# Softplus as one ScalarE function in a fused macaron block, with longer rings and a new order

**Profiler page.** The page is one execution under the profiler, slowest core; times in us unless marked ns, Lnnn a source line. Parts: engine busy times, 40 slices in busy tenths (PEclk is TensorE's granted clock), DMA queues, the critical chain, the costliest instruction groups (busy, mean ns, idle before and its releaser), DMA issues.

```text
span 835.1 us, 14030 instructions
## 1 busy us (share of the span) xinstructions
PE 656.1 (79%) x4946; PEld 538.0 (64%) x4946; DVE 678.4 (81%) x1089; ACT 555.2 (66%) x1165; POOL 662.1 (79%) x517
## 2 busy tenths in 40 slices
PE   4698595278879898888889889889889887147688
PEld 4486484166768676776678667767678766136567
DVE  4952799789978997898969996998789896899721
ACT  5662755866796768765895678676976597366141
POOL 0351498999899989989899989998999989699211
PEclk9898798779999999999999998999999999669889
DMA  9400269767865978396848795697839682897400
GB/s 362 134 1 8 95 153 204 175 136 158 187 153 125 204 170 185 65 214 134 188 104 185 152 192 138 137 192 167 189 83 216 146 183 71 186 197 147 89 1 26
DMA packets 42726, 122.12 MB, mean 146 GB/s; under 512 B 5920, under 2 KB 14880, under 8 KB 42656
## 3 DMA queue, kind: packets, MB, share of 16 engines
q0 software_dynamic: 19152, 69.74, 43.8%
q1 hardware_dynamic: 23504, 51.49, 20.5%
HBM read 47.03 MB, written 4.46 MB: 62 GB/s over the span
## 4 chain that ended last, share of the span: by engine, by line
POOL 32%; PE 22%; DVE 17%; ACT 12%; issue 12%; DMA 4%; DVEq 0%; POOLq 0%; ACTq 0%
PE work L428 15%; POOL shared L1215 13%; DVE states L988 10%; POOL hid_lo L1199 7%; POOL shared L1228 6%; PE stat L428 6%; DMA shared<-shared 4%; DVE shared L999 3%; ACT decay L787 2%; PE decay L428 1%; POOL shared L316 1%; DVE q L1033 1%; ACT q L805 1%; ACT tanh L725 1%; POOL sp_t L310 1%
## 5 line engine op out<-in xcount | busy, mean ns | idle before, releaser
L428 PE MATMUL work<-x_hi,q 128*128 128x256 f16 x1408 | 327.0, 281 | 41.0 <-DVE hid L954 22.7
L1215 POOL TENSOR_TENSOR shared<-shared,b_row 128x1024 f32<-128x1024 f32 x127 | 351.0, 2780 | 5.4 <-DVE states L988 4.6
L428 PE MATMUL work<-x_lo,q 128*128 128x256 f16 x1408 | 326.2, 281 | 0.0
L988 DVE TENSOR_TENSOR_SCAN states<-decay,last_state,shared 128x256 f32<-128x256 f32 x448 | 302.4, 737 | 8.4 <-ACT decay L787 2.4
L787 ACT ACTIVATE decay<-shared,a_neg 128x256 f32<-128x256 f32 x512 | 220.7, 468 | 85.4 <-DVE states L988 81.3
L1199 POOL TENSOR_TENSOR hid_lo<-hid,hid_hi 128x256 f16<-128x256 f32 x176 | 147.0, 1245 | 58.3 <-ACT hid_hi L733 58.1
L428 PEld LDWEIGHTS work<-x_hi,q 128*128 128x128 f16 x1408 | 142.7, 101 | 69.4 <-DVE hid L954 29.6
L428 PE MATMUL work<-hid_hi,q 128*128 128x256 f16 x693 | 165.2, 284 | 25.2 <-POOL hid_lo L1199 21.3
L1228 POOL DMA_DIRECT2D shared<-shared x126 | 152.9, 1218 | 20.2 <-DMA shared<-shared 19.3
L428 PE MATMUL work<-hid_lo,q 128*128 128x256 f16 x693 | 164.9, 284 | 0.0
L999 DVE TENSOR_TENSOR shared<-states,c_row 128x1024 f32<-128x1024 f32 x128 | 155.7, 1217 | 7.9 <-DVE states L988 0.5
(11 more groups left out here) (116 smaller groups left out, 709.1 us busy)
## 6 DMA issues: line engine op xcount, KB each, us to landing
shared<-shared POOLq DMA_DIRECT2D x133, 512.0 KB, 6.7
b_row<-bc_dram SPq DMA_DIRECT2D x32, 512.0 KB, 4.7
c_row<-bc_dram SPq DMA_DIRECT2D x32, 512.0 KB, 6.1
x_in<-xT SPq DMA_DIRECT2D x8, 512.0 KB, 7.6
outT<-shared SPq DMA_DIRECT2D x7, 512.0 KB, 3.4
shared<-w1T SPq DMA_DIRECT2D x4, 704.0 KB, 7.5
shared<-w2T SPq DMA_DIRECT2D x4, 704.0 KB, 11.7
shared<-w3T SPq DMA_DIRECT2D x3, 768.0 KB, 13.4
```

The lines of the kernel that those rows point to most:

```text
L428: return nc.tensor.matmul(out, lhsT, rhs, start=start, stop=stop)
L988: nc.vector.tensor_tensor_scan(out=states[:, k, :], data0=decay[pair][:, k % 2, :], data1=dbx[:, g % DBX_RING, k, :], initial=state, op0=A ...
L1215: nc.gpsimd.tensor_tensor(dbx[:, g % DBX_RING, :, :], u[:, par, :, :], bcast(b_row[:, group % 2, n % ROWS, :]), ALU.mult).then_inc(dbx_don ...
```

**Timings so far.**

| | before |
|---|---|
| time, median of three runs | 837.57 us |
| the profiled execution's own time | 836.91 us |
| its span in the profile | 835.1 us |
| busy: TensorE, VectorE, ScalarE, GpSimd | 656.1, 678.4, 555.2, 662.1 us |
| the chain that ended last: GpSimd, TensorE, VectorE, ScalarE | 32%, 22%, 17%, 12% |
| mean granted TensorE clock (of full speed) | 0.92 |

**Reference program.**

```python
def ffn(x, w1, w2, w3):                      # weights quantised to -1, 0, 1
    return bitlinear(sigmoid(bitlinear(x, w1)) * bitlinear(x, w2), w3)

def attn(x, W_x, W_dt, b_dt, A_log, D_param):
    xz = x @ W_x.T                           # dt_raw (128), b (16), c (16)
    dt = softplus(dt_raw @ W_dt.T + b_dt)
    a  = -exp(A_log)
    # for each of 16 states n and 512 channels d, over 2048 tokens t:
    #   h[t] = exp(dt[t] * a) * h[t-1] + dt[t] * b[t] * x[t];  y[t] += h[t] * c[t]
    return y + x * D_param

x = x + 0.5 * ffn(layernorm(x), w1, w2, w3)
x = x + attn(layernorm(x), ...)
x = x + 0.5 * ffn(layernorm(x), w1, w2, w3)
```

**Modification.** Softplus is taken from ScalarE's own function, straight from the projection's bank; the steps behind it and their scratch go. u is one multiplication on GpSimd (`dt_times_xln`), on VectorE in chunk 0. dt and u get tiles of their own, the ring of dt·b·x grows from 3 to 4 and the ring of products from 4 to 7. In the head, the exponential of a is moved ahead, and a one-element Softplus is called before the projections. All tables of places are new.

```diff
-DBX_RING, PROD_RING, X_RING, Y_RING = 3, 4, 3, 2
+DBX_RING, PROD_RING, X_RING, Y_RING = 4, 7, 3, 2
 AT_PE = dict(
-    xz=151, z0=151, z1=151,
+    xz=151, z0=151, z1=152,
...
 AT_ACT = dict(
-    bc_read=101, dt_raw=101, logs=[112, 112, 120, 120], z_read=[110, 110, 112, 112],
+    bc_read=102, dt_raw=102, z_read=[112, 112, 112, 112],
...
 AT_POOL = dict(
-    softplus=[131, 131, 131, 132],
+    u=132,
...
             def read_z(c, m, par, bank=stat):
                 act.wait_ge(z_done, 2 * c + m // 2 + 1)
-                nc.scalar.activation(sp_e[:, m, :], bank[:, m % 2, :], ACT.Abs, bias=bdt[:, m:m + 1])
-                nc.scalar.activation(dt[:, par, m, :], bank[:, m % 2, :], ACT.Relu,
+                nc.scalar.activation(dt[:, par, m, :], bank[:, m % 2, :], ACT.Softplus,
                                      bias=bdt[:, m:m + 1]).then_inc(z_read, 1)
-            def softplus_log(c, h):
-                if h == 0:
-                    act.wait_ge(z_read, KD * (c + 1))
-                    nc.scalar.activation(sp_e[:, :, :], sp_e[:, :, :], ACT.Exp, scale=-1.0).then_inc(sp_exp, 1)
-                elif h == 1:
-                    act.wait_ge(sp_exp, c)
-                    nc.scalar.activation(sp_t[:, :, :], sp_e[:, :, :], ACT.Identity, bias=ones[:, 0:1]).then_inc(sp_plus1, 1)
-                elif h == 2:
-                    act.wait_ge(sp_plus1, c)
-                    nc.scalar.activation(sp_t[:, :, :], sp_t[:, :, :], ACT.Identity, bias=minus_one[:, 0:1]).then_inc(sp_w, 1)
-                else:
-                    act.wait_ge(sp_exp, c)
-                    nc.scalar.activation(sp_l[:, :, :], sp_e[:, :, :], ACT.Ln, bias=ones[:, 0:1]).then_inc(sp_ln, 1)
             def decays(c, n, par, pair):
-                if g == 0:
-                    act.wait_ge(first_dt, pair + 1)
-                elif n == 0 and pair == 0:
-                    act.wait_ge(sp_tail, 3 * c)
+                if n == 0:
+                    act.wait_ge(z_read, KD * c + 2 * pair + 2)
...
+            nc.scalar.activation(idle_softplus[:, :], ones[:, 0:1], ACT.Softplus)
...
                 for m in range(2 * pair, 2 * pair + 2):
-                    nc.scalar.activation(sp_e[:, m, :], decay[pair][:, m % 2, :], ACT.Abs, ...)
-                nc.scalar.activation(sp_e[:, two, :], sp_e[:, two, :], ACT.Exp, scale=-1.0)
-            for pair in range(2):
-                nc.scalar.activation(sp_l[:, two, :], sp_e[:, two, :], ACT.Ln, bias=ones[:, 0:1])
+                    nc.scalar.activation(dt[:, 0, m, :], decay[pair][:, m % 2, :], ACT.Softplus,
+                                         bias=bdt[:, m:m + 1]).then_inc(z_read, 1)
...
-            def first_dt_and_u(pair, n):
+            def first_u_of(pair):
                 two = slice(2 * pair, 2 * pair + 2)
-                nc.vector.tensor_tensor(sp_t[:, two, :], sp_l[:, two, :], sp_t[:, two, :], ALU.add)
-                nc.vector.tensor_tensor(dt[:, 0, two, :], dt[:, 0, two, :], sp_t[:, two, :], ALU.add)
                 dve.wait_ge(z_read, 2 * pair + 2)
                 nc.vector.tensor_tensor(u[:, 0, two, :], dt[:, 0, two, :], xln[:, two, :], ALU.mult).then_inc(first_u, 1)
...
+            def dt_times_xln(c, par):
+                pool.wait_ge(z_read, KD * (c + 1))
+                nc.gpsimd.tensor_tensor(u[:, par, :, :], dt[:, par, :, :], xln[:, :, :], ALU.mult).then_inc(u_done, 1)
...
-                    for h in due(at(AT_POOL, c, "softplus"), now):
-                        softplus_step(pool, nc.gpsimd, c + 1, 1 - par, h)
+                    if now == at(AT_POOL, c, "u"):
+                        dt_times_xln(c + 1, 1 - par)
```

More of the change, by code:

```diff
@@ L45 @@
 AT_PE = dict(
[L46 to L51, removed]
@@ L52 @@
-    up2_last=[153, 153, 153, 153, 153, 153, 153, 153, 153, 153, 153], var0=153, var0_first=153, var1=143,
-    var1_first=153, var2=140, var2_last=153, xz=151, xz_first=153, z0=151, z0_first=153, z1=151, z1_first=153)
-AT_ACT = dict(
[L55 to L64, removed]
@@ L65 @@
-AT_DVE = dict(
[L66 to L71, removed]
@@ L72 @@
-AT_POOL = dict(
[L73 to L77, removed]
+    down1=[120, 122, 132, 141], down1_first=[123, 123, 141, 143], down2=[153, 153, 153, 153],
@@ new lines @@
+    down2_last=[153, 153, 153, 153], mean0=152, mean0_first=153, mean1=142, mean1_first=153, mean2=113,
+    mean2_last=103, spread0=153, spread0_first=153, spread1=150, spread1_first=153, spread2=141,
+    spread2_last=152, up1=[10, 61, 90, 90, 93, 93, 102, 102, 102, 103, 110],
+    up1_first=[10, 10, 60, 100, 100, 100, 100, 101, 101, 103, 120],
+    up2=[142, 142, 143, 150, 151, 151, 152, 152, 152, 152, 153],
+    up2_last=[152, 153, 153, 153, 153, 153, 153, 153, 153, 153, 153], var0=153, var0_first=153, var1=143,
@@ new lines @@
+    var1_first=153, var2=123, var2_last=141, xz=151, xz_first=153, z0=151, z0_first=153, z1=152, z1_first=153)
+AT_ACT = dict(
+    bc_read=102, bc_read_first=110, d_xln=152, d_xln_first=130, dt_raw=102, dt_raw_first=110,
+    gate1=[0, 2, 2, 12, 20, 30, 30, 31, 32, 40, 41], gate1_first=[0, 10, 10, 10, 12, 12, 22, 31, 32, 41, 41],
+    gate2=[81, 101, 110, 110, 120, 120, 130, 131, 132, 141, 142],
+    gate2_last=[61, 70, 72, 81, 90, 100, 100, 101, 102, 110, 111],
+    hi1=[11, 20, 20, 21, 30, 32, 40, 40, 41, 41, 42], hi1_first=[12, 12, 20, 20, 22, 31, 42, 42, 50, 50, 50],
+    hi2=[92, 111, 122, 131, 131, 140, 140, 140, 141, 142, 150],
+    hi2_last=[80, 80, 80, 90, 102, 110, 110, 120, 120, 120, 122], square0=122, square0_first=122, square1=80,
+    square1_first=90, square2=50, square2_last=22, std0=141, std0_first=140, std1=82, std1_first=91, std2=60,
+    std2_last=40, x_hi0=152, x_hi0_first=142, x_hi2=70, x_hi2_last=50, z_read=[112, 112, 112, 112],
+    z_read_first=[112, 112, 120, 120])
@@ new lines @@
+AT_DVE = dict(
+    centre0=130, centre0_first=130, centre1=73, centre1_first=82, centre2=50, centre2_last=30,
+    hid1=[2, 3, 12, 13, 22, 30, 32, 40, 40, 42, 43], hid1_first=[2, 3, 12, 20, 22, 30, 32, 40, 42, 43, 51],
+    hid2=[83, 110, 112, 121, 123, 130, 132, 140, 141, 142, 143],
+    hid2_last=[70, 72, 73, 90, 92, 100, 102, 110, 112, 113, 122], norm0=152, norm0_first=150, norm1=100,
+    norm1_first=101, norm2=63, norm2_last=50, recip0=141, recip0_first=142, recip1=92, recip1_first=93,
+    recip2=62, recip2_last=42, res1=[62, 71], res1_first=[70, 73], res2=[153, 153], res2_last=[150, 151])
@@ L80, in at @@
+AT_POOL = dict(
+    add_y=21, add_y_last=11, fold_sq0=140, fold_sq0_first=132, fold_sq2=50, fold_sq2_last=31,
+    lo1=[30, 30, 30, 31, 41, 41, 41, 41, 42, 42, 42], lo1_first=[21, 21, 40, 40, 50, 50, 50, 50, 50, 50, 50],
+    lo2=[112, 121, 141, 141, 141, 142, 142, 142, 150, 150, 150],
+    lo2_last=[100, 110, 120, 121, 121, 122, 130, 130, 130, 130, 130], u=132, u_first=132, x_lo0=152,
+    x_lo0_first=152, x_lo2=71, x_lo2_last=60)
 def at(table, c, name):
@@ L123, in macaron @@
         prod = carve(PROD_RING)
-        dt = carve(2)
-        u = carve(2)
         sums = carve(X_RING + Y_RING)
@@ L139, in macaron @@
         gam = sb("gam", [P, 3])
-        minus_one = sb("minus_one", [P, 1])
+        idle_softplus = sb("idle_softplus", [P, 1])
         idle_tanh = sb("idle_tanh", [P, 1])
@@ L144, in macaron @@
         x_in = sb("x_in", [P, 2, KD, TC])
-        sp_l = sb("sp_l", [P, KD, TC])
+        dt = sb("dt", [P, 2, KD, TC])
+        u = sb("u", [P, 2, KD, TC])
         xln = sb("xln", [P, KD, TC])
@@ L163, in macaron @@
         bc_dram = nc.dram_tensor("bc_dram", (2, BC, TC), F32, kind="Internal").ap()
-        sp_e = sb("sp_e", [P, KD, TC])
-        sp_t = sb("sp_t", [P, KD, TC])
         decay = [pb(f"decay{i}", [P, 2, TC]) for i in range(2)]
@@ L190, in macaron @@
         half_hi, half_lo = sem("half_hi"), sem("half_lo")
-        first_abs = sem("first_abs")
-        first_exp, first_ln, first_w_done = sem("first_exp"), sem("first_ln"), sem("first_w_done")
-        first_tail, first_dt, first_u = sem("first_tail"), sem("first_dt"), sem("first_u")
+        first_u = sem("first_u")
         first_dbx = sem("first_dbx")
@@ L223, in macaron @@
         z_done, z_read = sem("z_done"), sem("z_read")
-        sp_plus1 = sem("sp_plus1")
-        sp_exp, sp_w, sp_ln, sp_tail = sem("sp_exp"), sem("sp_w"), sem("sp_ln"), sem("sp_tail")
         u_done, d_xln_done = sem("u_done"), sem("d_xln_done")
@@ L300, in bcast @@
             return row.unsqueeze(1).to_broadcast([P, KD, TC])
-        def softplus_step(waits, engine, c, par, h):
-            if h == 0:
-                waits.wait_ge(sp_w, c)
-                engine.tensor_tensor(sp_t[:, :, :], sp_e[:, :, :], sp_t[:, :, :], ALU.subtract).then_inc(sp_tail, 1)
-            elif h == 1:
-                waits.wait_ge(sp_tail, 3 * c - 2)
-                waits.wait_ge(sp_ln, c)
-                engine.tensor_tensor(sp_t[:, :, :], sp_l[:, :, :], sp_t[:, :, :], ALU.add).then_inc(sp_tail, 1)
-            elif h == 2:
-                waits.wait_ge(sp_tail, 3 * c - 1)
```

(52 more changed lines are left out.)

**Effect.** The kernel now needs 2.8% less time.

The change makes the kernel faster: 815.99 us (median of four runs, 811.62 to 817.75) against 838.8 us beside it, a ratio of 0.9716 (95% interval 0.9665 to 0.9768). The forecast was 809 us, 792 to 827. The profiled execution took 811.62 us, with a span of 809.8 us; it is the quickest of the four, so differences of spans with it come out a few us too large. In the experiment with the reads of z at 110, one of four executions was in a slow state and took 2280.67 us; neither the median of the other three, 821.47 us, nor the ratio counts it (with it the median is 825.71 us).

What follows compares the result with a forecast made beforehand. The prediction took GpSimd to set the pace of the scan chunks, with VectorE's work next. From 837.6 us it took 25 us for the chunks and 3.4 us for the head, giving 809 us, range 792 to 827.

Steps and rivals of the forecast that it cites:

- GpSimd sets the pace of the chunks: Scan chunks: GpSimd, busy 82.88 of 90 us, sets the pace; the change takes 7.25 us of its work from each chunk.
- The period keeps nearly its 7 us above the busiest engine's work: Scan chunks: period falls from 88.7 to some 84.5 us, now near VectorE's 78.7 us of work; 25 us in all.
- At the head, a table load, a logarithm and two sums leave the chain: Head, before the first scan: the logarithm's table load, the logarithm and two sums go, saving 3.4 us.
- ScalarE standing at the reads of z, and the decays held back: Rival, chunks: TensorE's later second projection delays ScalarE and decays; 2 us net loss per chunk, about 850 us; slower given 0.06.
- The longer ring lets VectorE run ahead: Scan chunks: the longer product ring lets VectorE run further ahead of the accumulating DMAs; no separate size given.

**Why the direction was right and the two sizes were not.**

The kernel became 22.8 us faster, from 838.8 to 815.99 us. The main single cause is the head, the serial stretch ahead of the first scan, where Softplus as one function replaces the logarithm, the exponentials and the sums around them. With the new head alone, and every chunk as before, the kernel took 826.91 us, 11.2 us less by the ratio of 0.9866, about half of the whole gain. The other half comes from seven chunks, 2.0 us each by the scans (from the first scan of chunk 1 to the last scan 608.4 us before, 594.4 after), and there no part is enough by itself. Softplus in the chunks under the old order and the old rings gave 2.4 us beyond the head, the new order 5.5 us more, the longer rings 4.6 us more, by ratios of 0.9866, 0.9837, 0.9771 and 0.9716, whose intervals overlap from one step to the next. By the scans of one profiled execution of each, the three parts are 4.5, 4.2 and 5.0 us. Their sum, 12.6 us by the ratios, is surer than how it is divided.

**GpSimd sets the pace of the chunks.** Half right. It was the busiest engine, 82.88 of 90 us, but VectorE stood at 79.81. When Softplus took 32 us of GpSimd's work away over 200 to 650 us, under the old order but for two reads of z that stood two places earlier, GpSimd stood waiting for VectorE's scans and for ScalarE, and beyond the new head the time fell by 2.4 us by the ratios (5.4 by the medians), with 9 us as the most that the intervals allow. Adding work was not as cheap: with three whole-tile operations of GpSimd put into each of seven chunks of the changed kernel, it took 849.45 us, 33.5 us more. These stood in one row of 7.2 us ahead of the folded squares that TensorE needs, and TensorE's waits for those squares rose from 4.5 to 25.8 us over 200 to 740 us. So here work added at one place cost two thirds of its length, though GpSimd was then no busier than in the kernel before, while work taken away gave little under the old order. How much of the 33.5 us is the place was not tried.

**The period keeps nearly its 7 us above the busiest engine's work and becomes 84.5 us, so 4.2 us fall away per chunk, 25 us in all.** This is the term that was mis-sized: the chunks gave 14.0 us by the scans. VectorE's work was estimated rightly (78.7 us a chunk; 402.8 of 450 us busy after the change makes 77.8 us in the 86.9 us between two writings of u). But 84.5 us left only 5.8 us above it; the full 7 us would have given 85.7 us and, counted the same way, some 18 us in all. Measured, the period stayed 9.1 us above VectorE's work. The distance that bears on this had been there before the change: VectorE was busy 396.5 of 450 us, 78.2 us of a period of 88.7, so it already stood idle 10.5 us a chunk. VectorE's idle time has other owners than GpSimd, and taking work from GpSimd leaves them: over 200 to 740 us it stands for TensorE's second matrix product before the residual, for ScalarE's square root and for its tanh (us in total, times, longest).

```profile
DVE shared L914 <- PE work L405: 23.5, 7, 4.1
DVE rstd L891 <- ACT std L687: 12.6, 5, 2.5
DVE hid L907 <- ACT tanh L702: 10.8, 10, 2.0
```

In the kernel before, the same three links held 7.0, 17.0 and 25.8 us. Their sum is 49.8 us before and 46.9 us after: the waits moved more than they went away.

**At the head, a table load, a logarithm and two sums leave the chain, 3.4 us.** Right in kind, too small. The changed kernel's first scan is 9.2 us earlier. Of these, 1.5 us are already there when ScalarE starts to read z (84.18 us before, 82.71 after); the kernels with the new head show 88.1 or 88.2 us for the first scan where the granted clock of TensorE in the first 60 us was 0.94, as it was in the profile before, and 86.5 to 87.0 us where it was 0.80. So the chain from z to the first scan is the part of the change: 95.9 - 84.18 = 11.7 us before, 86.71 - 82.71 = 4.0 us after, 7.7 us less. The forecast counted the chain of waits from the logarithm's table load to the two sums and stopped there. It left out the reads in front: two Abs pairs and two exponentials took 84.18 to 87.07 us, four Softplus 82.71 to 84.42 us, 1.2 us less. And VectorE's timeline of the kernel before goes on:

```profile
90.59 0.69 DVE L1064 TENSOR_TENSOR shared<-shared,xln 128x512 f32<-128x512 f32 x1
91.20 0.87 DVE L1045 TENSOR_SCALAR shared<-decay,bdt 128x256 f32<-128x256 f32 x2
91.99 0.99 DVE L1051 TENSOR_SCALAR sp_t<-sp_e 128x512 f32<-128x512 f32 x1
93.01 0.69 DVE L1053 TENSOR_TENSOR sp_t<-sp_e,sp_t 128x512 f32<-128x512 f32 x1
93.81 0.69 DVE L1059 TENSOR_TENSOR sp_t<-sp_l,sp_t 128x512 f32<-128x512 f32 x1
94.53 0.69 DVE L1062 TENSOR_TENSOR shared<-shared,sp_t 128x512 f32<-128x512 f32 x1
95.26 0.69 DVE L1064 TENSOR_TENSOR shared<-shared,xln 128x512 f32<-128x512 f32 x1
95.86 1.27 DVE L988 TENSOR_TENSOR_SCAN states<-decay,shared 128x256 f32<-128x256 f32 x2
```

The decays and dt·b·x of the first half were ready by 92.8 us, but the second half's relu, correction, sums and u stood ahead of the scan in VectorE's program until 95.9 us, 3.1 us. The counted 3.4 us with these 1.2 and 3.1 make the 7.7. After the change only one multiplication of 0.69 us stands there:

```profile
84.44 0.69 DVE L998 TENSOR_TENSOR u<-dt,xln 128x512 f32<-128x512 f32 x1 [0.17 <-ACT dt L812]
86.71 2.44 DVE L941 TENSOR_TENSOR_SCAN states<-decay,shared 128x256 f32<-128x256 f32 x4 [1.57 <-ACT decay L747]
```

By the ratios the head gave 11.2 us where 3.4 were forecast and the rest 12.6 where 25 were, 7.8 us too little and 12.4 too much. The two errors partly cancel, and it is by this luck that the total of 809 us lies as near as it does. The head's 11.2 us have an interval of 7.8 to 14.7 us, so they are not at odds with the 7.7 us of the chain and the 8.9 us by which the first scan came earlier in that kernel's trace.

**ScalarE standing at the reads of z, and the decays held back, could cost more than GpSimd gives.** In the changed kernel it did not: VectorE waited for no decay over 200 to 740 us. But where the reads stand is worth as much as the rival feared, mostly in another way. With the new function, the old order and the four reads at place 112, the kernel took 848.1 us; with them two places earlier, at 110, 821.47 us. With the reads at 112, they stood behind decays and a table load and held up TensorE for 34.5 us over 200 to 740 us, while VectorE waited 2.4 us for decays. At 110 TensorE waited 12.7 us, and VectorE 21.7 us for decays behind the reads, which is the way that the forecast had named, and it cost far less.

**Softplus's table.** The forecast charged the chunks nothing for it. The rows agree: there is one load per chunk at the Softplus, as there was one at the logarithm, and 62 loads in the whole execution where there were 63.

```profile
L735 ACT ACT_TABLE_LOAD  x7: 1283/1283/1283, 141.4 to 661.1; - x7
```

The Trainium skill, page "ScalarE: Activation LUTs", section "What ACT_TABLE_LOAD costs", gives about 1283 ns for a load, the same for every set; this trace shows 1283 ns for Softplus's. The same page's section "Table sets: the hidden batching unit" says that cheap functions such as relu and abs are in every set. The trace agrees: the kernel before read z with Abs and Relu in 0.47 us each with no load in front, so its reads could be spread over two places without a switch of tables, while behind Softplus's the next exponential or tanh had a load in front (at 145.91 and 400.64 us in the changed kernel). Spread in the same way with decays between, Softplus's reads would by this pay for more loads; that was not run.

**The longer ring lets VectorE run ahead.** It gave little, if anything: with the rings of 3 and 4 put back the changed kernel took 818.18 us, 2.2 us more by the medians, 4.6 us by the ratios, inside overlapping intervals; under the old order 2 us. The 33.5 us that GpSimd then waits for a slot come out of time that it has to spare.

**What to carry to other kernels.**

Here two engines lay within 5% of each other, and work taken from the busier one gave back little of its length, and that only as the order was fitted to it. To price such a change, take the idle time that the second engine already has per period, 10.5 us here, and ask which of its waits have to do with the first. In a serial head, follow the chain past the operation that is removed to what stands next in the same engine's program: of the 7.7 us that the head's chain lost here, 3.1 us were the removed work of the second half. Ask of each read of a bank in PSUM that several steps share what waits ahead of it in its engine's program, since that holds up the engine that wants the bank too: here the place of four reads was worth 23 to 27 us.

**What the runs showed beyond that.**

Three whole-tile operations of GpSimd per chunk cost 33.5 us when they were added to the fitted order, and their removal gave 2 to 5 us in the old order. The granted clock of TensorE in the first 60 us takes one of two values in the profiled executions, 0.94 (the kernel before and three others) or 0.80 (the changed one and three others), and with the new head the first scan is 1.1 to 1.7 us earlier with the lower one. The windows of 10 to 30 and of 40 to 50 us, of the kernel before and then of the changed one, fit this (busy us and instructions of TensorE, its weight loads, VectorE, ScalarE and GpSimd, then the granted clock, the DMA share and GB/s):

```profile
10.00:30.00 20.00, 10.37 (x47) 9.36 (x48) 15.03 (x15) 18.24 (x26) 5.59 (x3) 1.00 1.01 359
40.00:50.00 10.00, 10.00 (x78) 8.30 (x76) 5.15 (x7) 7.51 (x12) 2.35 (x4) 0.83 0.00 0
```

```profile
10.00:30.00 20.00, 10.43 (x47) 9.43 (x48) 15.04 (x15) 18.24 (x26) 5.65 (x3) 0.53 1.00 356
40.00:50.00 10.00, 10.00 (x85) 8.55 (x84) 6.47 (x7) 8.13 (x14) 3.34 (x5) 0.90 0.00 0
```

The lower clock of the changed kernel, 0.53 on the mean and so close to the lower of the two levels (1.2 GHz), falls where TensorE is busy for half of the time, and it does the same 47 matmuls there; from 40 to 50 us, where TensorE is busy throughout, the changed kernel has the higher clock, and it does 85 matmuls instead of 78. In the other six profiles it is the same: 0.52 to 0.54 and then 0.88 to 0.93, or 1.00 and then 0.82 to 0.84. What sets which of the two comes was not tried. With four slots instead of three in the ring of dt·b·x, GpSimd's multiplication rose from 2613 to 2804 ns on the mean (163 to 690 us): its idle time before it fell from 26.8 to 0.1 us, and its busy time rose from 253.4 to 272.6 us, so most of the wait for a slot came back as longer operations.
